# Scores and maxima of the second attention on half arrays, in rounds of a key block

## The diff under test

- Each tile of scores is now made of three passes of 64 rows. Two tiles stand side by side: one on rows 0 to 63 of the array, the other on rows 64 to 127, in two banks. The 64 rows of the three passes hold, in pieces, high x high, the two mixed products and a part of low x low; the last row of the third pass holds the maxima.
- The maxima are one pass of 64 rows, for two heads side by side; short ones put several heads into one bank.
- Each row block has six stackings of queries in place of four and three of keys in place of two, with other pieces for GpSimd to make.
- The plan goes by rounds of one key block: two steps of two score tiles each, the maxima between them, and then the value product of the round before. Scores have four banks; maxima and side work share a ring of three.
- The exponentials of the first attention use one buffer in place of two; some tensors lie elsewhere, and the experts' weights are loaded later.

```diff
-AV_LAG = 3
...
-ST_BANKS = (0, 1)
-MX_BANKS = (2, 4, 5)
+HALF = 64
+PASSES = 3
+AV_LAG = 1
+DIAG_LAG = 3
...
+PAIR_BANKS = ((0, 1), (2, 4))
+RING = (5, 6, 7)
...
+    for k, (i, j) in enumerate(rounds):
+        at = k - start[i]
...
+        for m in range(2):
+            plan += part[cut[m]:cut[m + 1]]
+            plan.append(("st", i, m, j))
+        plan += part[cut[2]:cut[3]]
...
+        plan += [step for *_, step in sorted(later[k], key=lambda x: x[:4])]
...
+                banks = [RING[(turned + n) % len(RING)] for n in range(2 if step[0] == "mx" else 1)]
...
                 elif kind == "tq":
-                    g = step[2]
-                    if g == 2:
-                        pe.wait_ge(q_high, 4 * i + 4)
+                    p, r = step[2:]
+                    pe.wait_ge(q_split, SPLITS * (2 * i + p + 1))
                     for m in range(HG):
-                        last = nc.tensor.matmul(misc(T)[0:2 * KD, m * P:(m + 1) * P], qs[:, 1 + HG * g + m, :, :], idr[:], start=True, stop=True)
+                        last = nc.tensor.matmul(misc(T)[:, m * P:(m + 1) * P], qs[:, HG * p + m, r, :, :].rearrange("p s d -> p (s d)"), idr[:], start=True, stop=True)
                     last.then_inc(filled, 1)
                 elif kind == "mx":
...
-                    last = nc.tensor.matmul(psum[:, MX_BANKS[m % MB], 0:k1 - k0], qT[0:2 * KD, i % 3, h * P:(h + 1) * P],
-                                            kT[0:2 * KD, 0, k0:k1], start=True, stop=True)
-                    last.then_inc(max_filled, 1)
+                    width = k1 - k0
+                    for m in range(count):
+                        for s in range(2):
+                            last = nc.tensor.matmul(psum[:, bank_of[step][s], m * width:(m + 1) * width],
+                                                    qT[side(s), i % 3, 0, p, (m0 + m) * P:(m0 + m + 1) * P], kT[side(s), 0, k0:k1], start=True, stop=True)
+                            if m == count - 1:
+                                last.then_inc(max_filled, 1)
...
                 elif kind == "st":
...
-                    cols = slice(g * BANK, (g + 1) * BANK)
-                    nc.tensor.matmul(psum[:, tile_bank(n), :], kT[0:2 * KD + 1, 0, j * P:(j + 1) * P], qT[0:2 * KD + 1, i % 3, cols],
-                                     start=True, stop=False)
-                    nc.tensor.matmul(psum[:, tile_bank(n), :], kT[0:2 * KD, 1, j * P:(j + 1) * P], qT[0:2 * KD, i % 3, cols],
-                                     start=False, stop=True).then_inc(tile_filled, 1)
+                    _, _, p, j = step
+                    n = tile_no[i, 2 * p, j]
...
+                    if n >= 4:
+                        pe.wait_ge(tile_exp, n - 2)
+                    for r in range(PASSES):
+                        for s in range(2):
+                            last = nc.tensor.matmul(psum[:, tile_bank(n + s), :], kT[side(s), r, j * P:(j + 1) * P], qT[side(s), i % 3, r, p, :],
+                                                    start=(r == 0), stop=(r == PASSES - 1))
+                            if r == PASSES - 1:
+                                last.then_inc(tile_filled, 1)
```

More of the change, by code:

```diff
@@ L99, in plan_layers @@
     early = {}
-    for i in range(4):
+    for i in range(3):
         for m, step in enumerate(project(i)):
             early[i + 10, m] = step
-        for m, step in enumerate(stack(i) if i < 3 else []):
+        for m, step in enumerate(stack(i) if i < 2 else []):
             early[i + 11, m + 4] = step
     first, second = maxima(0), maxima(1)
+    spread = {3: first[0:1], 6: first[1:2], 9: second[0:1], 11: second[1:2], 13: second[2:3], 15: second[3:4]}
+    for n, step in zip((0, 1, 2, 4, 5, 7, 8, 10, 11, 12), stack(2) + project(3)):
+        spread[n] = spread.get(n, []) + [step]
@@ L107, in plan_layers @@
     plan = []
[L108 to L113, removed]
+    for n in range(NB):
+        plan.append(("lf", n))
+        plan += spread.get(n, [])
+        if n == 9:
+            plan.append(("nr", 0))
+        if n == 12:
             plan.append(("nm", 0))
-    plan += [("nr", 1), ("st", 0, 0, 0), ("nm", 1)]
@@ L116, in plan_layers @@
-    late = []
-    slot = 0
-    side = []
+    plan += [("nr", 1), ("lt",), ("lh",), ("nm", 1)]
+    rounds = [(i, j) for i in range(NB) for j in key_blocks(i)]
+    start = {i: rounds.index((i, i)) for i in range(NB)}
+    later = {n: [] for n in range(len(rounds) + 8)}
     for i in range(NB):
[L120 to L126, removed]
-        prep = (stack(i + 2) if 1 <= i < NB - 2 else []) + (project(i + 3) if 1 <= i < NB - 3 else [])
[L129 to L161, removed]
@@ L162, in plan_layers @@
-    plan += [x[2] for x in sorted(late)] + experts(len(EXPERT_BLOCKS) - 1)
+        for j in list(range(i)) + [i]:
+            lag = min(DIAG_LAG, i + 2) if j == i else AV_LAG
+            later[rounds.index((i, j)) + lag].append((0, i, j == i, j, ("av", i, j)))
+        end = start[i] + max(i + AV_LAG, min(DIAG_LAG, i + 2))
+        for m, kind in enumerate(("yt", "yn", "yo")):
+            later[end + m + 1].append((1, i, 0, 0, (kind, i)))
+    firsts = [first for first, _ in EXPERT_BLOCKS]
@@ new lines, in plan_layers @@
+    for t, (block, count) in enumerate(EXPERT_BLOCKS[:-1]):
+        a = start[block + count] + 7
+        z = start[block + count + EXPERT_BLOCKS[t + 1][1]] - 1 if t + 2 < len(EXPERT_BLOCKS) else len(rounds) - 1
+        steps = experts(t)
+        for n, step in enumerate(steps):
+            later[a + (z - a) * n // len(steps)].append((3, t, 0, n, step))
+    for k, (i, j) in enumerate(rounds):
+        at = k - start[i]
+        if i == 0:
+            maxi, by = maxima(2)[:4], 1
+        elif i == 1:
+            maxi, by = maxima(2)[4:], 1
+        elif i < NB - 1:
+            maxi, by = maxima(i + 1), i
+        else:
+            maxi, by = [], 1
+        part = maxi[min(at, by) * len(maxi) // by:min(at + 1, by) * len(maxi) // by]
+        cut = [len(part) * m // 3 for m in range(4)]
+        if len(part) == 2:
+            cut = [0, 1, 1, 2]
+        for m in range(2):
+            plan += part[cut[m]:cut[m + 1]]
+            plan.append(("st", i, m, j))
+        plan += part[cut[2]:cut[3]]
+        if at + 1 == by and maxi and i > 0:
+            plan.append(("nr", i + 1))
+        prep = (stack(i + 2) if 1 <= i < NB - 2 else []) + (project(i + 3) if 1 <= i < NB - 3 else [])
+        prep_by = max(1, (i + 1) * PREP // 100)
+        for n, step in enumerate(prep):
+            if min(n * prep_by // len(prep), i) == at:
+                later[k].append((2, i, 0, n, step))
+        plan += [step for *_, step in sorted(later[k], key=lambda x: x[:4])]
+        if at + 1 == by and maxi and i > 0:
+            plan.append(("nm", i + 1))
+        plan += NORM_AT.get((i, at), [])
@@ L164, in plan_layers @@
+    for k in range(len(rounds), len(rounds) + 8):
+        plan += [step for *_, step in sorted(later[k], key=lambda x: x[:4])]
+    plan += experts(len(EXPERT_BLOCKS) - 1)
     spaced, gate, turns = [], None, 0
@@ L185, in build @@
     max_no, tile_no, av_no = {}, {}, {}
+    bank_of, turned = {}, 0
+    free_after, waits_for = {}, {}
     for step in all_steps:
+        if step[0] in EMPTIES or step[0] == "mx":
+            if turned < len(early):
+                banks = [EARLY_BANK]
+            else:
+                banks = [RING[(turned + n) % len(RING)] for n in range(2 if step[0] == "mx" else 1)]
+            turned += len(banks)
+            bank_of[step] = banks
+            waits_for[step] = [free_after[bank] for bank in banks if bank in free_after]
         if step[0] in EMPTIES:
@@ L191, in build @@
             emptied.append((who, tally[who]))
+            free_after[banks[0]] = emptied[-1]
         elif step[0] == "mx":
-            max_no[step] = len(max_no)
+            max_no[step] = 2 * len(max_no)
+            for n in range(2):
+                free_after[banks[n]] = ("max", max_no[step] + n + 1)
         elif step[0] == "st":
-            tile_no[step[1:]] = len(tile_no)
+            for s in range(2):
+                tile_no[step[1], 2 * step[2] + s, step[3]] = len(tile_no)
         elif step[0] == "av":
             av_no[step] = len(av_no)
+    bank_at = [bank_of[step][0] for step in turn]
     av_order = {}
@@ L201, in build @@
     tile_keys = {n: key for key, n in tile_no.items()}
+    last_unit = {step[1]: no + 2 for step, no in max_no.items()}
     def av_count(n):
@@ L301, in build @@
         xn2 = YR
-        x1h = s_tok
+        x1h = X1
         logit = take(NB * E).rearrange("p (b e) -> p b e", b=NB)
@@ L509, in follow @@
                 T = turn.get(step)
-                if T is not None and turn_before(T) is not None:
-                    wait_emptied(pe, turn_before(T))
+                for who, count in waits_for.get(step, []):
+                    wait_count(pe, who, count)
                 if kind == "lf":
@@ L933, in _ @@
```

(25 more changed lines are left out.)

275 lines of the change are left out of this document (139 added, 136 removed).

## The program it belongs to

```python
q = (x @ Wq).reshape(b, t, H, D).transpose(0, 2, 1, 3)        # H = 16, D = 64
ckv = x @ Wkva
kv_latent, k_rope = (ckv[:, :, :R], ckv[:, :, R:])             # R = 16, ROPE = 32
kv = (kv_latent @ Wkvb).reshape(b, t, H, NOPE).transpose(0, 2, 1, 3)
q = jnp.concatenate([q_nope, _rope(q_rope)], axis=-1)
k = jnp.concatenate([kv, _rope(k_rope)], axis=-1)
v = jnp.concatenate([kv, jnp.zeros_like(k_rope)], axis=-1)
att = jnp.einsum('bhqd,bhkd->bhqk', q, k) / jnp.sqrt(jnp.float32(D))
att = jnp.where(mask, att, jnp.float32(-jnp.inf))              # lower triangle
att = jax.nn.softmax(att, axis=-1)
y = jnp.einsum('bhqk,bhkd->bhqd', att, v)
```

## Baseline

| what | value |
| --- | --- |
| time, median of three runs | 926.23 us |
| the profiled execution: span from first to last instruction (its own device time is not listed apart) | 928.9 us |
| TensorE matmuls, busy | 869.9 us (94%) |
| VectorE busy | 534.3 us (58%) |
| ScalarE busy | 500.8 us (54%) |
| GpSimd busy | 275.6 us (30%) |
| TensorE's share of the chain that ended last | 85% |
| granted TensorE clock, mean | 0.977 |

### One profiled run, no edit

The page is one execution under the profiler, slowest core; times in us unless marked ns, Lnnn a source line. Parts: engine busy times, 40 slices in busy tenths (PEclk is TensorE's granted clock), DMA queues, the critical chain, the costliest instruction groups (busy, mean ns, idle before and its releaser), DMA issues.

```text
span 928.9 us, 14194 instructions
## 1 busy us (share of the span) xinstructions
PE 869.9 (94%) x4394; PEld 538.3 (58%) x4394; DVE 534.3 (58%) x1570; ACT 500.8 (54%) x955; POOL 275.6 (30%) x414
## 2 busy tenths in 40 slices
PE   4879997988999999999999999999999999999995
PEld 2656654655556655566666565565656655565553
DVE  6432521365567677665768676766677758750213
ACT  3555455515556665645565565646556555546641
POOL 2200276604776454142624141031411000002001
PEclk9899999997999999999999999999999999999996
DMA  5000000000000000000000000000000000000000
GB/s 163 1 1 0 1 1 1 0 1 2 1 1 1 2 1 1 1 1 12 1 2 1 1 1 1 1 1 13 1 1 2 1 1 1 1 13 1 1 8 4
DMA packets 7928, 5.86 MB, mean 6 GB/s; under 512 B 1776, under 2 KB 6832, under 8 KB 7856
## 3 DMA queue, kind: packets, MB, share of 16 engines
q1 hardware_dynamic: 7856, 4.96, 1.8%
HBM read 3.77 MB, written 1.05 MB: 5 GB/s over the span
## 4 chain that ended last, share of the span: by engine, by line
PE 85%; ACT 4%; DVE 3%; issue 2%; POOL 2%; SPq 1%; DMA 1%; DVEq 0%; ACTq 0%; POOLq 0%
PE psum L542 15%; PE psum L560 14%; PE psum L573 14%; PE psum L562 13%; PE psum L495 6%; PE psum L419 5%; PE psum L607 4%; PE psum L621 3%; PE psum L522 2%; PE psum L533 2%; PE psum L639 2%; ACT region L705 2%; PE psum L641 2%; PE psum L640 2%; DVE region L947 1%
## 5 line engine op out<-in xcount | busy, mean ns | idle before, releaser
L741 ACT ACTIVATE region<-psum 128x512 f32<-128x512 f32 x544 | 318.0, 598 | 239.2 <-PE psum L562 227.4
L947 DVE TENSOR_REDUCE region<-psum 128x1 f32<-128x512 f32 (+3 forms) x576 | 333.0, 598 | 168.1 <-PE psum L542 164.5
L560 PE MATMUL psum<-qT,kT 97*128 97x512 f32 x544 | 248.6, 457 | 2.3 <-DMA qT<-neg_maxT 1.0
L542 PE MATMUL psum<-kT,qT 96*128 96x512 f32 (+3 forms) x640 | 233.3, 399 | 3.2 <-DVE region L947 1.8
L562 PE MATMUL psum<-qT,kT 96*128 96x512 f32 x544 | 216.5, 398 | 0.0
L542 PEld LDWEIGHTS psum<-kT,qT 96*128 96x128 f32 x640 | 121.8, 191 | 115.9 <-DVE region L947 48.5
L573 PE MATMUL psum<-region,val 128*32 128x512 f32 x1088 | 143.3, 609 | 0.7 <-ACT region L741 0.7
L560 PEld LDWEIGHTS psum<-qT,kT 97*128 97x128 f32 x544 | 103.5, 190 | 57.2 <-ACT region L741 30.7
L1124 POOL TENSOR_SCALAR_AFFINE_SELECT region<-region 128x512 f32<-128x512 f32 x64 | 40.0, 635 | 264.1 <-ACT region L741 263.4
L562 PEld LDWEIGHTS psum<-qT,kT 96*128 96x128 f32 x544 | 104.3, 192 | 20.3 <-issue 7.5
L895 DVE TENSOR_REDUCE hmax<-psum 128x1 f32<-128x1024 f32 x32 | 39.2, 1225 | 81.2 <-PE psum L641 79.4
(11 more groups left out here) (164 smaller groups left out, 882.9 us busy)
## 6 DMA issues: line engine op xcount, KB each, us to landing
X<-in_x SPq DMA_DIRECT2D x4, 256.0 KB, 4.3
out<-region SPq DMA_DIRECT2D x3, 256.0 KB, 2.3
wall<-in_w_all SPq DMA_DIRECT2D x1, 408.0 KB, 3.3
weg<-in_w_eg SPq DMA_DIRECT2D x1, 288.0 KB, 3.7
weu<-in_w_eu SPq DMA_DIRECT2D x1, 288.0 KB, 4.1
staging<-in_w_nope SPq DMA_DIRECT2D x1, 256.0 KB, 2.9
staging<-in_w_out SPq DMA_DIRECT2D x1, 256.0 KB, 3.2
wed<-in_w_ed SPq DMA_DIRECT2D x1, 256.0 KB, 4.1
```

Source lines behind the costliest of these rows:

```text
L542: last = nc.tensor.matmul(psum[:, MX_BANKS[m % MB], 0:k1 - k0], qT[0:2 * KD, i % 3, h * P:(h + 1) * P], kT[0:2 * KD, 0, k0:k1], start=True ...
L560: nc.tensor.matmul(psum[:, tile_bank(n), :], kT[0:2 * KD + 1, 0, j * P:(j + 1) * P], qT[0:2 * KD + 1, i % 3, cols], start=True, stop=False)
L741: nc.scalar.activation(pb[:, n % SLOTS, :], psum[:, tile_bank(n), :], ACT.Exp, scale=SCALE_B).then_inc(tile_exp, 1)
L947: last = nc.vector.tensor_reduce(part_max[:, i % 2, h, c:c + 1], scores[:, 0:diag], AX.X, ALU.max)
```

## Expected

The prediction took TensorE, 99% busy from 300 to 900 us in the second attention, to set the pace: 926 - 112 + 30 = 844 us, likely between 806 and 892.

## Measured

Run time went up by 6.1%.

The changed kernel takes 985.05 us (median of four runs, 984.25 to 985.4) against 926.8 us for the kernel before (four runs): a ratio of 1.0613, with a 95% interval from 1.0574 to 1.0653. It is 58 us slower.

A forecast was written before the change was run, and what follows sets the result against it.

The forecast's parts named there:

- 112 us of work off TensorE: Second attention: net gain on TensorE's path from cheaper scores and maxima, less the added stackings; 112 us.
- 30 us of new waits: TensorE in the second attention: VectorE 85% loaded from 300 to 800 us, three shared banks for five; 30 us lost.
- Two row halves run at the same time: Scores and maxima in the second attention: both half arrays run simultaneously; the whole predicted gain hangs on this.
- strongest way to a slower kernel: Row halves do not overlap: scores take 375 us instead of 250, maxima gain nothing, total about 1065 us; slower 0.11.
- 62 us off the scores and 62 off the maxima: Second attention: scores fall from 250 to 188 us, and half of the maxima's 125 us goes; 62 us each.
- 12 us for more stackings: TensorE: six stackings of queries for four and a third key copy add about 12 us.

## Looking back

### Why the prediction was wrong

The forecast was 844 us, faster with a chance of 0.87; the measured time is 985.05 against 926.8 us, 58 us slower. The main cause is that TensorE, which works in order, got new waits that cost more than the half arrays saved. The forecast took 112 us of work off TensorE and added 30 us of new waits. In the profiled executions TensorE's busy time fell by 33 us and its idle time rose by 87, from 59 to 146 us. 49 us are lost before the causal attention's third row block, where the change has hardly anything to save; in the other 14 blocks waits at PSUM banks and dearer side work took all of the saving. Two causes were taken away one at a time: most of GpSimd's added splitting (31 us) and a late copy out of a shared bank (25 us).

- **Two row halves run at the same time.** Right. Six pairs of half-array matmuls start within 1.39 us, 0.23 for a pair, the time of one full pass before. In the last block, which has no maxima, a round fell from 3.06 to 2.59 us. The "strongest way to a slower kernel", halves that don't overlap, is not what happened.
- **62 us off the scores and 62 off the maxima.** The price of a pass was right, but only part of the saving arrived. From the start of a matmul to the start of the next, over blocks 2 to 15, scores and maxima together fell by 70 us, with what belongs to side work counted there. 56 us of what is left are maxima that start late behind a score step. They wait for one of three shared banks: with VectorE's reductions halved the median wait there is gone, and with a fourth bank nearly all of it (though the scores are then slower too).
- **12 us for more stackings.** Too small, and the step left out what else side work pays. The stackings alone are 432 matmuls at 0.113 us in place of 288 at 0.084, about 25 us. In blocks 2 to 15 side work went from 126 to 192 us, 66 more. About 16 of that are stackings, about 20 the return from full-array side work to half arrays (about 0.2 us at some 100 places), and the other 30 waits and slow clock. Too few banks are a small part: with five banks for maxima and side work, as many as before, the time behind side work fell by only 13 us. Spreading the projections and stackings out between the score steps, with the expert gate's copy moved up, took the kernel from 960.3 to 1017.0 us. There were then 136 returns to half arrays instead of 109, GpSimd's results were needed sooner, and the granted clock over the blocks fell from 0.99 to 0.94; how much is due to each is open.
- **30 us of new waits on TensorE, from a VectorE 85% loaded.** This is the step that failed worst: the size was a third of the 87 us, and the engine was in the main wrong. TensorE's idle time in the 14 blocks rose from 8 to 69 us while VectorE was at 62%. With 120 us of VectorE's reductions left out the kernel took 962.4 us and TensorE still stood idle 56 us there; with a third of the score passes left out it took 972.4. Neither engine's own work sets the pace alone. The sum looked at how full each engine is. It should have looked at how many banks each step holds, and until which copy.
- **Bank scarcity on both sides.** With the gate's copy moved up, scores had four banks, and maxima and side work three. One bank moved from the scores to the others took 37 us off the maxima's waits but made the scores wait for exponentials, and the time went from 960.3 to 1013.2 us; with two banks moved it went to 1078.4. A pair side by side fills two banks at once and frees them one by one, so a double buffer takes four. The Trainium skill's page "TensorEngine Tiling (Array Packing)", section "Restrictions and Gotchas", says that row tiling raises the pressure on PSUM, and its section "PSUM Bottleneck" that tiling does not speed up the emptying; the runs agree, with 53 us for the one bank moved.
- **One late copy.** ScalarE's copy of the expert gate out of PSUM stood behind the next score step and kept one of the three banks that maxima and side work use in turn. With it right behind the gate the kernel took 960.3 us, 25 less, though the waits named for it add up to 18 us; the granted clock over the 14 blocks also rose from 0.97 to 0.99, which can be the rest.
- **Nothing was said of the front, where 49 of the 58 us arose.** The forecast counted stackings on TensorE only and left GpSimd out, which now makes the pieces of three passes: its busy time rose from 276 to 372 us, and its chain for a row block takes 17 us instead of 11. In the first attention ScalarE stood 6 us at a time at a buffer that GpSimd still read, and TensorE behind ScalarE; the last exponential there came at 205.7 instead of 183.0 us. With most of the added splitting left out (a chain of 13.8 us) the kernel took 954.4 us, 31 less, and the last exponential came at 194.1 us. The effect was separate from the banks: on the version with a fourth ring bank the same edit gave 28 us.
- **The clock.** The granted clock from 101 us to that last exponential was 0.87 against 0.98, and 0.69 against 0.79 in the first two blocks. A score step's records span 1.51 us at the 1.2 GHz level and 0.89 at 2.4 GHz. Length times missing clock went from 9 to 31 us up to the end of block 1 and from 0 to 19 us in the 14 blocks after it. If every extra microsecond of that delayed the end, it would be 41 of the 58 us; that is an upper bound, worked out from the clock records. It fell where TensorE had stood idle, and rose to 0.95 in the first of these stretches when GpSimd's work was cut. The low clock can thus be a cost that the waits themselves brought. It was not varied alone, so its share of the 58 us is open.

What stays open: 34 of the front's 49 us remain with GpSimd's work cut. They hold what is left of its longer chain, more and earlier stackings (135 stacking matmuls up to the end of block 1, against 78) and the clock. In blocks 1 and 2 ten side steps stand together in a round, at the low clock; spreading them did not help (block 1 ended at 296.2 instead of 288.8 us), and no run tells the number of stackings, their order and the clock apart. Also, the two edits that helped most, less work for GpSimd (31 us) and the gate's copy at once (25 us), were not run together on the kernel with three shared banks.

### What to carry to other kernels

A matmul that is twice as cheap because two of them stand side by side also fills two banks at once: before counting the gain, count banks, and for each the copy that frees it. When an in-order engine is 99% busy and the others are at 60 to 70%, the 30 to 40% are not slack that can be used up, since the waits come from buffers and order long before an engine is full. And follow the inputs of the faster operation back: here their making fell to GpSimd, outside TensorE's count but on its path.

### What the runs showed of the hardware

- Two half-array matmuls of 64 rows and 512 columns in two banks cost 0.23 us together, like one full pass; so do their two weight loads (twelve take 1.38 us, 0.115 each), which leaves little room between them. The Trainium skill's page "TensorEngine Tiling (Array Packing)", section "Theoretical Speedup", states up to two times for 64 rows; the trace agrees.
- Going from full-array side work to scores on half arrays costs about 0.2 us. Start to start it took 0.20 us (median of 24), where scores on 96 and 97 rows were recorded 0.03 us behind (median of 162). With the interval to the next pass counted too, a 128-column transpose took 0.30 instead of 0.11 us and a 512-column expert matmul 0.63 instead of 0.43. Behind the six expert matmuls that have 64 rows themselves the next half-array matmul started after 0.02 us. In the kernel before, expert matmuls that go from 128 to 64 rows or back are 0.20 us apart, and two of 128 rows 0.11. The Trainium skill's page "TensorEngine Tiling (Array Packing)", section "Key Properties", says that a change of tiling mode drains the engine. The 0.2 us fit that, but no run varied it alone.
- A matmul's recorded start can run ahead of its work. A score matmul was recorded 0.03 us behind the second of two 512-column expert matmuls, and the next one 0.64 us later instead of 0.23. A sum of start-to-start times by kind needs the interval behind each change of kind as well.
- A wait of 18 us in the view of waits was worth 25 us when it was taken away. The view names the last releaser of each wait, and what follows the wait in order is delayed too. In this case the granted clock over these blocks also rose, from 0.97 to 0.99, worth up to 10 us.
